# Normed self-attention stage: the input transpose moved one pass later, two projections moved within the pass, and a wait per score bank

### Which function is being tuned?

```python
def _ln(v, w, b):                      # over the 16 elements of a head
    mu = jnp.mean(v, axis=-1, keepdims=True)
    var = jnp.mean(jnp.square(v - mu), axis=-1, keepdims=True)
    return (v - mu) * jax.lax.rsqrt(var + LN_EPS) * w + b

# x: (32, 100, 256), 16 heads of 16
k = _ln(heads(x @ Wk.T), kln_w, kln_b)
q = _ln(heads(x @ Wq.T), qln_w, qln_b)
v = heads(x @ Wv.T)
p = softmax(causal(q @ k.T / 4))       # (32, 16, 100, 100)
y = merge(p @ v) @ Wu.T
out = layernorm(x + y)
```

### What was edited?

`turn_x` and the copy of its result handle batch n+2 in round 0 instead of n+3 in round 3; `project_kq` of batch n+2 goes from round 0 to round 1; `project_v` of batch n+1 and its copy go from round 2 to round 3. With x turned one pass later, the pipeline has one pass less of lead-in, loads run four batches ahead instead of five, and the unrolled passes around the loop are fewer. In `maxima`, VectorE waits for each score bank by itself rather than once for all four; `stand` is a wait and a semaphore increment as instructions of their own.

```diff
         def passes(eng, body):
-            for n in range(-3, 2):
+            for n in range(-2, 2):
                 body(n // 2, n % 2)
-            with eng.Fori(1, B // 2 - 2) as m:
+            with eng.Fori(1, B // 2 - 1) as m:
                 body(m, 0)
                 body(m, 1)
-            for n in range(B - 4, B + 2):
+            for n in range(B - 2, B + 2):
                 body(n // 2, n % 2)
...
             def body(m, u):
-                if there(m, u, 5):
-                    load(*shift(m, u, 5))
+                if there(m, u, 4):
+                    load(*shift(m, u, 4))
...
-            for n in range(-5, 4):
+            for n in range(-4, 4):
                 body(n // 2, n % 2)
-            with sp.Fori(2, B // 2 - 3) as m:
+            with sp.Fori(2, B // 2 - 2) as m:
                 body(m, 0)
                 body(m, 1)
-            for n in range(B - 6, B + 3):
+            for n in range(B - 4, B + 3):
...
                 pe.wait_ge(*v_done.at(n, -1))
-                pe.wait_ge(*xT_done.at(n, 0))
...
-            def project_v(m, u):
-                n = 2 * m + u
-                if there(m, u, 1):
+            def project_v(m, u, ahead):
+                n = 2 * m + u
+                if ahead:
                     pe.wait_ge(*xT_done.at(n + 1, 1))
...
                     if r == 0 and there(m, u, 2):
+                        turn_x(*shift(m, u, 2))
+                    if r == 1 and there(m, u, 2):
                         project_kq(*shift(m, u, 2))
                     if r == 1 and there(m, u, -2):
                         project_out(*shift(m, u, -2))
                     if r == 3 and there(m, u, 1):
                         scores(*shift(m, u, 1), 0)
-                    if r == 2 and there(m, u, 1):
-                        project_v(*shift(m, u, 1))
-                    if r == 3 and there(m, u, 3):
-                        turn_x(*shift(m, u, 3))
+                        project_v(*shift(m, u, 1), ahead=there(m, u, 2))
...
+                    if r == 0 and there(m, u, 2):
+                        copy_x(*shift(m, u, 2))
                     if r == 1 and there(m, u, 2):
                         squares(*shift(m, u, 2))
-                    if r == 2 and there(m, u, 1):
+                    if r == 3 and there(m, u, 1):
                         copy_v(*shift(m, u, 1))
-                    if r == 3 and there(m, u, 3):
-                        copy_x(*shift(m, u, 3))
...
                 dve.wait_ge(*exp_done.at(n, 4 * r - 12))
-                stand(dve, turns, *sc_done.at(n, 4 * r + 4))
                 for j in range(4):
+                    stand(dve, turns, *sc_done.at(n, 4 * r + j + 1))
                     dve.tensor_tensor_reduce(sm[:, r, j, :], sc[j][0:S, 0:S], cm[:, :], -1 / 4, 3e38, ALU.add, ALU.min,
```

### What did one profiled run look like?

One profiled execution on the slowest core, in us unless ns is written; L12 is line 12 of the kernel. 1 busy time (PEld: TensorE's weight loads), 2 busy tenths in 40 slices (PEclk: granted clock), 3 DMA queues, 4 the chain that ended last, 5 costly groups with the idle time before them and its releaser, 6 DMA issues. The chain is left out here.

```text
span 4200.4 us, 83513 instructions
## 1 busy us (share of the span) xinstructions
PE 3214.4 (77%) x21166; PEld 1978.4 (47%) x21166; DVE 2282.9 (54%) x10359; ACT 2197.4 (52%) x6653; POOL 1466.1 (35%) x2228
## 2 busy tenths in 40 slices
PE   7999997888888824888857777777777776687772
PEld 5666665566666512444424444444444444344441
DVE  1222222566666685666658788878887882211112
ACT  3433333566666602777647777777777773221110
POOL 1111112355545545555424434434443441110005
PEclk9999999899999966888768777887878785899996
DMA  1000000111111011000010000000000002205773
GB/s 61 20 12 12 14 14 19 46 39 36 38 36 36 22 37 49 22 23 21 20 36 19 16 18 16 18 16 18 15 18 16 18 8 93 108 32 195 227 231 110
DMA packets 111885, 189.45 MB, mean 45 GB/s; under 512 B 11150, under 2 KB 95886, under 8 KB 105550
## 3 DMA queue, kind: packets, MB, share of 16 engines
q1 hardware_dynamic: 102094, 166.32, 12.8%
q10 hardware_dynamic: 7200, 14.68, 0.9%
q0 software_dynamic: 2400, 6.56, 0.5%
HBM read 149.90 MB, written 37.62 MB: 45 GB/s over the span
## 5 line engine op out<-in xcount | busy, mean ns | idle before, releaser
L3033 DVE MAX8 sa_cand<-sa_s 128x8 f32<-128x45 f32 (+3 forms) x3328 | 405.5, 191 | 38.7 <-ACT sa_s L2879 32.4
L2762 PE MATMUL sa_tr<-sa_ident,sa_s 128*128 128x128 f32 (+3 forms) x1248 | 280.3, 343 | 189.2 <-POOL sa_s L2638 120.5
L852 ACT ACTIVATE ca_p<-ca_sm,ca_nb 100x361 f32<-100x361 f32 x512 | 301.8, 591 | 212.2 <-DVE ca_nb L936 211.2
L672 POOL TENSOR_SCALAR ca_p<-ca_p,ca_rec 100x361 f32<-100x361 f32 x512 | 286.9, 579 | 344.5 <-DVE ca_rec L950 344.2
L2638 POOL TENSOR_SCALAR sa_s<-sa_s,sa_unit,sa_nu 128x361 f32<-128x361 f32 (+1 forms) x416 | 261.4, 645 | 319.3 <-DVE sa_nu L3124 319.3
L2762 PEld LDWEIGHTS sa_tr<-sa_ident,sa_s 128*128 128x128 f32 (+3 forms) x1248 | 187.8, 181 | 289.2 <-issue 279.1
L2887 ACT ACTIVATE sa_s<-sa_s,sa_nt 128x361 f32<-128x361 f32 (+1 forms) x416 | 244.0, 590 | 126.8 <-DVE sa_nt L3085 126.8
L936 DVE CUSTOM_DVE_ANT_0 ca_sm<-ca_sc,ca_mb 100x361 f32<-100x361 f32 x512 | 252.3, 526 | 71.8 <-PE ca_sc L759 59.1
L2629 POOL TENSOR_TENSOR sa_over<-sa_cand,sa_tc 128x384 f32<-128x384 f32 (+1 forms) x128 | 113.1, 884 | 479.2 <-DVE sa_tc L3052 278.3
L2895 ACT ACTIVATE sa_spare_a<-sa_s,sa_nu 128x361 bf16<-128x361 f32 (+1 forms) x416 | 247.5, 596 | 57.0 <-DVE sa_nu L3126 56.8
L2913 ACT ACTIVATE sa_pT<-sa_tr 128x512 f32<-128x512 f32 (+5 forms) x384 | 182.7, 498 | 125.8 <-PE sa_tr L2762 123.3
(11 more groups left out here) (323 smaller groups left out, 7717.3 us busy)
## 6 DMA issues: line engine op xcount, KB each, us to landing
ea_we<-m_experts SPq DMA_DIRECT2D x40, 1024.0 KB, 6.5
ea_wd<-m_experts SPq DMA_DIRECT2D x40, 512.0 KB
ca_cTs<-cT SPq DMA_DIRECT2D x32, 361.0 KB
sa_cTs<-cT SPq DMA_DIRECT2D x32, 361.0 KB
rows_in<-me_zeros ACTq DMA_DIRECT2D x1, 7168.0 KB
ea_xe<-rows_in SPq DMA_DIRECT2D x40, 128.0 KB
rows_out<-ea_ye ACTq DMA_DIRECT2D x40, 128.0 KB
ca_ms<-mask SPq DMA_DIRECT2D x32, 141.0 KB
```

Of the source, the lines that this page charges most:

```text
L672: ins = pool.tensor_scalar(p[:, r, j, :], p[:, r, j, :], rec[:, r, j:j + 1], 1.0, ALU.mult, ALU.mult)
L852: act.activation(p[:, r, j, :], sm[:, r % 2, j, :], ACT.Exp, bias=nb[:, r % 2, j:j + 1], scale=-1.0, accum_out=den[:, r, j:j + 1]).then_in ...
L2762: mm = pe.transpose(tr[f % 2][0:kn, c0:c0 + rows], s[0:rows, u, i, k0:k0 + kn], ident[0:rows, 0:rows])
L3033: ins = dve.max(cand[0:rows, i, q, :], s[0:rows, u, i, PART[q]:PART[q + 1]])
```

### What were the times without the change?

| | us |
|---|---|
| median of 3 executions | 4193.28 |
| lowest, highest | 4192.69, 4202.18 |
| the profiled execution's own time | 4202.18 |
| its span in the trace | 4200.4 |
| first and last start of the stage's last step, `na_xn` | 1698.6, 2102.8 |

### What did the forecast say?

The prediction took a loop of waits through TensorE, ScalarE and VectorE to bound the stage: 4.1 + 3.7 + 5.9 = 13.7 us a pass against 13.65, so no change beyond 0.3%, 4195 us, range 4170 to 4220 us.

### Faster or slower?

New time over old: 1.0075, so slower.

| | before | changed |
|---|---|---|
| median, us | 4194.68 (5 executions) | 4231.94 (5 executions) |
| lowest, highest, us | 4192.69, 4202.18 | 4221.62, 4243.72 |
| profiled execution, span, us | 4200.4 | 4216.2 |
| the stage: 31 passes, first to last sum of squares, us | 420.4 | 451.3 |
| passes over 15.5 us | 0 | 11 |

The changed kernel is slower: the ratio is 1.0075, with a 95% interval of 1.0054 to 1.0095, or about 31 us; the two medians lie 37 us apart. In the traces the stage alone takes 451.3 - 420.4 = 30.9 us more. The two spans differ by only 15.8 us, since the rest of the program, whose code is the same, happened to take 15 us less in this execution.

What follows compares the result with a forecast made beforehand.

Steps and rivals of the forecast that it cites:

- a loop through TensorE, VectorE and ScalarE: In the stage no engine is full; waits through these three engines set the pass, 13.65 us before the change.
- First term: From the k and q projection's start to VectorE's sum of squares: 4.1 us, 1.6 less than before.
- Second term: From the sum of squares to the transpose of round 1: 3.5 us, plus 0.2 for three more waits.
- Third term: From the transpose of round 1 back to the k and q projection: 5.9 us, 1.4 more than before.
- The price of the waits: Three more waits ahead of VectorE's maxima, estimated at 0.2 us a pass.
- The slower side: The projection falls into a stretch of lower granted clock: 14.3 us a pass, 4213 us; chance of slower 0.33.
- The faster side: ScalarE's exponentials and copies overlap, the v projection's 1.1 us is hidden: 13.0 us a pass, 4174 us; chance 0.32.
- One lead-in pass less: At the start of the stage, one pass less before the loop takes about 1 us off.

### Why was the prediction wrong?

The forecast was 4195 us, no change beyond 0.3%, within 4170 to 4220 us. Measured were 4231.94 us against 4194.68 us, a ratio of 1.0075 (1.0054 to 1.0095).

The main cause is TensorE's clock. In the changed kernel TensorE stands idle for 2.6 to 2.9 us in each pass, before the transpose of round 1; it had been 1.25 us. About 1 us behind that idle time the granted clock is at the lower of its two levels (1.2 GHz), and in 11 of the 31 passes it is there in the k and q projection too: the v projection takes 2.03 us instead of 1.08, and these passes 15.7 to 16.6 us instead of some 13.9. Over the stage the granted clock is 0.81 instead of 0.87 and the time 451.3 us instead of 420.4. With three useless matmuls put into the idle time, and nothing else altered, the changed kernel went from 4231.94 to 4205.28 us (from 1.0075 to 1.0022 of the kernel before), at a granted clock of 0.88. With one wait for four score banks instead of one for each, the same filler took it from 4212.89 to 4148.67 us, 0.987 of the kernel before, and the clock from 0.74 to 0.99. The Trainium skill, in "TensorE: Matmul & The Clock Gate", under "What's actually happening", says that the throttled state is the default and that activity lifts it; by that rule work of no use can pay for itself, and the trace agrees, 22 to 27 us back for about 1.5 us of extra matmuls in each of 32 passes.

The length of one gap does not rank these kernels, though. The clock was lower still, 0.71 to 0.78, in kernels whose gaps were shorter (1.7 to 2.4 us once a pass, or two of 0.6 to 1.9 us). What in the placing of the gaps brings it down is not shown; that it is down, and what this costs, is.

Of the parts of the change that bring the slowdown about, two were measured alone in the kernel before. The wait for each score bank costs 1.0095, 35.6 us; the move of the k and q projection behind the transposes of round 1 costs 1.0057, 18.5 us by the medians. Both together, with x turned a pass later, cost 1.0135; the move of the v projection into round 3, the last part, then takes that down to the 1.0075 of the whole change.

Step by step:

- That a loop through TensorE, VectorE and ScalarE sets the pass, and which instructions it links: right. In the changed kernel it runs from the k and q projection to the sum of squares, the transpose of round 1, the scores, the v projection, its copy, the exponentials, and back.
- First term, projection to sum of squares, forecast 4.1 us: too long at the full clock, where it is 3.2 to 3.3 us (the projection takes 1.96 us, not the 2.94 us of the old trace, which had part of it at the lower clock); too short in a long pass, 4.2 to 4.9 us. The mean is 3.8 us.
- Second term, sum of squares to the transpose, forecast 3.5 us plus an estimated 0.2 for three more waits: 3.8 to 4.0 us measured, so the waits cost 0.3 to 0.5 us in this one group. The maxima start 0.31 us apart instead of 0.18: 0.13 us for each wait.
- Third term, from the transpose back to the projection, forecast 5.9 us: this is the step that failed. It was summed from durations that the old trace had mostly at the higher clock. In the changed kernel the term took 6.6 to 7.1 us in a pass where the clock recovered, and 7.7 to 8.3 us where it did not, with a mean of 7.1 us. In the good passes of the kernel with the filler alone, which has the same waits and a clock of 1.00, it took 6.05 us. With one wait besides it took 5.55 us, so that the 5.9 us came near by some luck: the term left out 0.5 us for the waits and was 0.35 us too long without them.
- The price of the waits is the other term that was mis-sized. It was put at 0.2 us a pass, all of it ahead of the transpose. At the full clock a pass took 13.12 us with the waits and 12.26 us without them, 0.86 us, of which 0.5 us falls in the third term. By this alone the new order would still have won: 13.12 to 13.33 us at the full clock are less than the 13.87 us of the kernel before as it ran. A pass of the changed kernel took 14.8 us in the mean behind the first two, and the difference of some 1.6 us is the clock's.
- The slower side was named rightly, as the projection falling into a stretch of lower granted clock at 14.3 us a pass, but it was not the forecast and stopped short of the 14.8 us. The old trace had the sign, in these rows:

```profile
1643.45 1.96 PE L1497 MATMUL na_kq<-na_wkq,na_xT 128*100 128x512 f32 x4 [1.23 <-ACT na_xT L1596]
...
1818.64 0.43 PE L1525 MATMUL na_sc<-na_kz,na_qT 32*100 32x100 f32 x8 [0.85 <-DVE na_nb L1693]
...
1819.42 0.90 PE L1536 MATMUL na_tr<-na_ident,na_p 100*100 100x100 f32 x4 [0.34 <-DVE na_p L1707]
...
1820.25 0.56 PE L1547 MATMUL na_ov<-na_pT,na_vm 100*32 100x100 f32 x8
...
1820.74 2.92 PE L1497 MATMUL na_kq<-na_wkq,na_xT 128*100 128x512 f32 x4
```

Behind idle times of 1.25 and 0.85 us a group of transposes took 0.90 us instead of 0.55, a value product 0.56 instead of 0.38, and the projection 2.92 us where it had taken 1.96 us at the start of the stage. The forecast never asked how TensorE's idle time would be placed after the change.

- The faster side, 13.0 us a pass or less, exists too: 13.12 us in good passes with the filler, and 12.3 to 12.5 us with one wait besides. The clock keeps the changed kernel from it.
- One lead-in pass less, put at 1 us: from the first load of the stage to the first sum of squares it took 15.5 us instead of 16.3, but the next passes took more than that back. The second sum comes 7.38 us after the first in both kernels, and the third 12.45 us after it against 10.76.

What stays open: outside the stage the kernels are the same, yet the trace of the kernel before spent 3780 us there and the seven others 3762 to 3777 us. The medians of the fastest kernel and of the kernel before are 59 us apart on one chip; the stage shows 420.4 - 381.1 = 39 us of it, and the rest is not explained. For the waits alone in the old order, their own length would be 31 x 0.86 = 27 us of the 35.6 us, an estimate that carries over the price found in the new order; the rest would be the clock, which went from 0.87 to 0.78 with them. Open is what the kernel before would take at the full clock, since a filler in its own gaps was not tried. The claim is therefore that the new order without the added waits and at the full clock beats the old kernel as it ran, not that it beats the old order at an equal clock.

### What carries over to other kernels?

Before moving work on TensorE, mark where it will stand idle afterwards, and price what follows these gaps at the lower clock too: here the clock cost some 1.6 us of a pass of 14.8 us, more than the 0.9 us a pass by which the kernel got slower. Putting a matmul back where a gap had opened is no sure cure: with the v projection back in its old place one gap shrank, another of 1.42 us opened, and the kernel took 4254.61 us. Where a trace shows the same instruction at two durations, the sum needs to say which of them will hold. A wait and an increment put between operations that had run back to back on VectorE have a price of their own, here 0.13 us each and 0.86 us a pass, and finer waits are worth it only where the operation really stands waiting for the first of its inputs.

### What did the runs show of the hardware that was not expected?

- Useless matmuls that fill an idle gap made a kernel faster: 4231.94 to 4205.28 us with the added waits, and 4212.89 to 4148.67 us without them, where the granted clock rose from 0.74 to 0.99.
- Shorter idle gaps went with a granted clock no higher than one of 2.6 to 2.9 us in a pass did (0.81): 0.74 with one gap of 1.7 to 2.4 us (one wait), 0.71 with gaps of 1.3 to 1.9 and 1.4 us (the v projection put back), 0.78 with gaps of 1.7 and 0.9 to 1.1 us (the waits alone). In the kernel with filler and one wait the gap left is 0.8 to 0.9 us and the clock stays up.
- The passes of a kernel whose clock goes up and down repeat in patterns: 14.93 and 15.8 us in turn with the waits alone, 13.6, 13.9, 13.8 and 16.6 us in the later part of the changed kernel.
